# First cross-attention: the second exponential stays in SBUF, and a score bank is released by the clip

### Which function is being tuned?

```python
b, n, _ = latents.shape                      # 8 batches, 64 latents, 256 wide
s = context.shape[1]                         # 1024 context rows
lat = layer_norm(latents, ln_lat_g, ln_lat_b)
ctx = layer_norm(context, ln_ctx_g, ln_ctx_b)
q = (lat @ Wq).reshape(b, n, HEADS, DHEAD).transpose(0, 2, 1, 3)   # 16 heads of 64
kv = ctx @ Wkv
k, v = jnp.split(kv, 2, axis=-1)
...
k = apply_rope(k, cos[None, None], sin[None, None])
attn = jnp.einsum('bhnd,bhsd->bhns', q, k) * DHEAD ** (-0.5)
attn = jnp.clip(attn, -11.0, 11.0)
attn = jax.nn.softmax(attn, axis=-1)
out = jnp.einsum('bhns,bhsd->bhnd', attn, v)
return out.transpose(0, 2, 1, 3).reshape(b, n, INNER) @ Wo + bo
```

### What does the change do?

Three edits. The second exponential is written over its argument in SBUF (`clipped`), where it went to the score bank in PSUM. The subtraction reads it from there, so that both of its inputs now lie in SBUF. The scores of tile n wait for the clip of tile n-2 where they waited for its subtraction; and the clip no longer waits for the exponential of tile n-2 (VectorE's own order puts it behind the subtraction of that tile).

```diff
@@ exponentials, ScalarE
             nc.scalar.activation(p_hi[n % NH][:], clipped[n % 2][:], ACT.Exp, scale=DH ** -0.5)
-            nc.scalar.activation(score_ps[t % 2], clipped[n % 2][:], ACT.Exp, scale=DH ** -0.5).then_inc(exp_done, 1)
+            nc.scalar.activation(clipped[n % 2][:], clipped[n % 2][:], ACT.Exp, scale=DH ** -0.5).then_inc(exp_done, 1)
@@ clip, VectorE
             dve.wait_ge(score_mm, n + 1)
-            if n >= 2:
-                dve.wait_ge(exp_done, n - 1)
             nc.vector.tensor_scalar(clipped[n % 2][:], score_ps[t % 2], top, -top, ALU.min, ALU.max).then_inc(clip_done, 1)
@@ split, VectorE
-            nc.vector.tensor_tensor(out=p_lo[n % NH][:], in0=score_ps[t % 2], in1=p_hi[n % NH][:].bitcast(F32),
+            nc.vector.tensor_tensor(out=p_lo[n % NH][:], in0=clipped[n % 2][:], in1=p_hi[n % NH][:].bitcast(F32),
                                     op=ALU.subtract).then_inc(p_split, 1)
@@ score, TensorE
             if n >= 2:
-                pe.wait_ge(p_split, n - 1)
+                pe.wait_ge(clip_done, n - 1)
```

### What did one profiled run look like?

One profiled execution on the slowest core, in us unless ns is written; L12 is line 12 of the kernel. 1 busy time (PEld: TensorE's weight loads), 2 busy tenths in 40 slices (PEclk: granted clock), 3 DMA queues, 4 the chain that ended last, 5 costly groups with the idle time before them and its releaser, 6 DMA issues.

```text
span 769.5 us, 11797 instructions; the slowest of 8 cores (766.8 to 769.5 us)
## 1 busy us (share of the span) xinstructions
PE 729.4 (95%) x4288; PEld 583.0 (76%) x4288; DVE 558.4 (73%) x1099; ACT 407.8 (53%) x715; POOL 227.9 (30%) x256
## 2 busy tenths in 40 slices
PE   2798999999999999999999999999999999999997
PEld 1466788888888888888888888888776366678844
DVE  4678899889969989986997997778466653335323
ACT  3456567775856776675677666575412414221331
POOL 2453244334324334332434433334600100001000
PEclk9998999999999999999999999999999999999999
DMA  8410010020020001002002000006099972899710
GB/s 238 154 56 0 1 56 8 2 62 8 1 62 1 8 8 56 8 8 56 8 0 63 6 3 8 1 9 168 7 284 281 311 217 66 266 280 308 242 56 4
DMA packets 56377, 65.10 MB, mean 85 GB/s; under 512 B 14760, under 2 KB 47992, under 8 KB 56320
## 3 DMA queue, kind: packets, MB, share of 16 engines
q1 hardware_dynamic: 56320, 64.36, 28.1%
HBM read 64.22 MB, written 0.10 MB: 84 GB/s over the span
## 4 chain that ended last, share of the span: by engine, by line
PE 73%; DVE 14%; issue 7%; DMA 2%; ACT 2%; POOL 1%; POOLq 0%; DVEq 0%; SPq 0%; ACTq 0%
PE ps L218 13%; PE ps L220 12%; PE ps L219 12%; PE ps L813 12%; PE ps L1699 3%; PE ps L1722 3%; DVE kcos L605 2%; DVE room L588 2%; PE ps L859 2%; PE ps L162 2%; PE ps L782 2%; PE ps L869 2%; DVE ksin L607 2%; DVE p_lo L624 2%; DVE clipped L616 1%
## 5 line engine op out<-in xcount | busy, mean ns | idle before, releaser
L448 POOL TENSOR_TENSOR keys<-kcos,ksin 128x512 f32<-128x512 f32 x128 | 164.2, 1283 | 306.0 <-DVE ksin L607 306.0
L517 ACT ACTIVATE p_hi<-clipped 128x512 fp32r<-128x512 f32 x128 | 81.3, 635 | 166.8 <-DVE clipped L616 166.8
L813 PEld LDWEIGHTS ps<-qblk,keys 128*128 128x128 f32 x1024 | 133.3, 192 | 14.3 <-POOL keys L448 2.7
L813 PE MATMUL ps<-qblk,keys 128*128 128x128 f32 x1024 | 136.7, 277 | 1.9 <-POOL keys L448 1.8
L616 DVE TENSOR_SCALAR clipped<-ps 128x512 f32<-128x512 f32 x128 | 87.6, 685 | 40.8 <-PE ps L813 40.1
L218 PE MATMUL ps<-zT_hi,wk_hi 128*128 128x512 f32 x256 | 112.7, 440 | 0.3 <-DVE kcos L605 0.2
L218 PE MATMUL ps<-p_hi,z_hi 128*128 128x512 f32 x256 | 102.2, 399 | 5.0 <-DVE p_lo L624 2.7
L605 DVE SCALAR_TENSOR_TENSOR kcos<-ps,kbias,cosT 128x512 f32<-128x512 f32 x128 | 94.9, 741 | 8.3 <-ACT ksin L509 8.0
L219 PE MATMUL ps<-zT_lo,wk_hi 128*128 128x512 f32 x256 | 100.5, 393 | 0.0
L220 PE MATMUL ps<-p_hi,z_lo 128*128 128x512 f32 x256 | 100.5, 392 | 0.0
L220 PE MATMUL ps<-zT_hi,wk_lo 128*128 128x512 f32 x256 | 100.4, 392 | 0.0
(11 more groups left out here) (334 smaller groups left out, 974.8 us busy)
## 6 DMA issues: line engine op xcount, KB each, us to landing
columns<-in_ctx_T SPq DMA_DIRECT2D x8, 1024.0 KB, 10.4
context<-in_ctx SPq DMA_DIRECT2D x8, 1024.0 KB, 13.8
e_up<-in_L_ffn_W SPq DMA_DIRECT2D x8, 1024.0 KB, 15.7
e_down<-in_L_ffn_W SPq DMA_DIRECT2D x8, 1024.0 KB, 15.2
room<-in_ctx SPq DMA_DIRECT2D x7, 1024.0 KB, 6.8
e_up<-in_L_ffn_w SPq DMA_DIRECT2D x8, 512.0 KB, 9.5
e_down<-in_L_ffn_w SPq DMA_DIRECT2D x8, 512.0 KB, 13.1
spiral_w<-in_L_attn_w SPq DMA_DIRECT2D x2, 1024.0 KB, 10.5
```

The source lines that it names most:

```text
L448: nc.gpsimd.tensor_tensor(out=keys[u % 2][:, t % HALF, (t // HALF) * HS:(t // HALF + 1) * HS], in0=kcos[t % 2][:], in1=ksin[t % 2][:], op= ...
L517: nc.scalar.activation(p_hi[n % NH][:], clipped[n % 2][:], ACT.Exp, scale=DH ** -0.5)
L813: last = nc.tensor.matmul(score_ps[t % 2][:, j * P:(j + 1) * P], keys[u % 2][:, j, t * P:(t + 1) * P], qblk[u % 2][:, j].rearrange("p a n ...
```

### How long did it take before?

| | before |
|---|---|
| median of 3 runs | 771.59 us (770.61 to 771.97) |
| profiled execution: its time, its span | 771.27 us, 769.5 us |
| spans of the cores | 766.8 to 769.5 us |
| TensorE matmul busy | 729.4 us, 95% |
| VectorE, ScalarE, GpSimd busy | 558.4, 407.8, 227.9 us |
| clip, L616, out of PSUM, 128 times | mean 685 ns |
| rounded exponential, L517, into SBUF | mean 635 ns |
| second exponential, L518, into PSUM | mean 587 ns |
| subtraction for p_lo, L624 | mean 684 ns |
| kcos, L605 (PSUM and SBUF inputs) | mean 741 ns |
| ksin, L607 (two SBUF inputs) | mean 754 ns |
| key addition on GpSimd, L448 | mean 1283 ns |

### Did it help?

New time over old: 1.0118, so slower.

The changed kernel took 780.1 and 780.9 us, beside 770.6 to 772.0 us before: a ratio of 1.0118, 95% interval 1.0094 to 1.0143, about 9.1 us slower.

What follows compares the result with a forecast made beforehand. The prediction took TensorE to bound the stage up to the last unit; there +0.4, +0.35 and some +0.3 us summed to about +1.1 us, giving 772.7 us, range 771.0 to 779.0.

Steps and rivals of the forecast that it cites:

- TensorE bounds the stage: Up to the last unit, TensorE is busy 59.37 of 60 us, so the wait taken from the scores returns no time.
- the subtraction keeps its place: On VectorE beside GpSimd's key addition, the subtraction was to start first still and stay near 0.69 us.
- a delay of the addition by 0.45 us: GpSimd's key addition was to start about 0.45 us later, beside a subtraction with two SBUF inputs.
- The lead of the subtraction: The subtraction's 0.16 us start ahead of the key addition was to shrink to some 0.13 us through the longer second exponential.
- The feared opposite order: GpSimd first on every tile: subtraction held about 1.2 us, 115 tiles costing about 70 us, 840 us; no chance given.
- one of about 1 us behind a query block: Once a unit, a subtraction finding GpSimd's query block first is held about 1 us, mostly covered by TensorE's queue.
- 0.4 for the late last addition: In the last unit, the chain leaves the delayed last key addition: +0.4 us.
- 0.35 for the exponentials: In the last unit, the second exponential into SBUF takes 0.05 us more, 7 times: +0.35 us.
- 0.3 for holds by small operations on GpSimd: In the last unit, GpSimd's small operations hold VectorE: some +0.3 us.

### Why was the prediction wrong?

**The cause.** The kernel took 780.5 us where it had taken 771.5, because a longer instruction on GpSimd holds VectorE several times in a row. Since the change the VectorE subtraction has two SBUF inputs. Beside it GpSimd's key addition, which starts 0.15 us later, takes 1.66 us instead of 1.28. Some VectorE instructions behind the subtraction also collide with GpSimd: the normalisations of the next context, the addition of the output bias, and `z_lo`, the remainder of the rounded context. They are then held until that later end, some 0.4 us longer each time. The stage runs 16 units of 8 tiles, and the normalisations stand in the last three tiles of odd units. In an odd unit three or four such holds follow each other, VectorE enters the next unit 1.2 to 1.6 us later, and TensorE runs dry there. At six such boundaries this costs 8.0 of 9.1 us, and at three of them 0.45 us more in the tile before. With only the subtraction's input changed, the kernel before took about 779.6 us (ratio 1.0109); with its additions merely begun 0.42 us later behind two memsets, it took 779.98 us.

**The pace of the stage.** The prediction said that TensorE bounds the stage, so that the wait removed from the scores gives nothing back. Nothing came back. But "TensorE is busy 59.37 of 60 us" was read as cover for every delay of VectorE. In the same row VectorE stood at 56.02 us, which the prediction noted without drawing on it, and before the change TensorE already had a longer gap at three of the boundaries (4.5 us where 3.63 us is the pace).

**Who is held.** Right: the subtraction keeps its place and its 0.68 us, and GpSimd is the one that waits. Predicted was a delay of the addition by 0.45 us; it ended 0.38 us later. The lead of the subtraction did not shrink to 0.13 us as predicted; it is 0.16 us in the median, before and after. The feared opposite order (GpSimd first on every tile, 840 us) happened on no ordinary tile. The Trainium skill says in "SBUF — State Buffer", section "Who interferes with whom", that a VectorE instruction with two SBUF inputs contends with a GpSimd instruction that reads SBUF, and that issue order decides who blocks. The traces agree: 1.28 us became 1.66 us with one operand moved from PSUM to SBUF, and returned to 1.28 us when it was moved back. Where a query block of GpSimd started 0.09 us ahead, it was VectorE's `ksin` that was held: it took 1.51 us, where the median is 0.74.

**The step that failed: what waits for a late addition.** The prediction took the 0.45 us as free except for the last addition of the stage. It counted no later VectorE instruction that would be held by the longer addition: its only hold before the last unit was one of about 1 us behind a query block, and that TensorE's queue was to cover for the most part. The trace of before held the warning: three normalisations directly behind a subtraction took 1.63 us, of which the first took 0.98 us where an unhindered one takes 0.40. Of all 48 between 95 and 480 us, before and after the change (ns, least, median and greatest):

```profile
L588 DVE TENSOR_SCALAR room<-room,ctx_mv,ctx_rstd x48: 400/403/995, 120.1 to 446.8; 128x256 f32<-128x256 f32 x48
...
L588 DVE TENSOR_SCALAR room<-room,ctx_mv,ctx_rstd x48: 398/402/1390, 122.0 to 456.6; 128x256 f32<-128x256 f32 x48
```

The first normalisation behind a subtraction ended 0.15 us after GpSimd's addition, all 18 times in both traces and 18 times again in the kernel with the two memsets. So their end was set by GpSimd's end, not by their own work. Why an instruction with only one full-sized SBUF input is held at all, no run here shows. Move the addition and they move with it:

```profile
127.29 0.68 DVE L624 TENSOR_TENSOR p_lo<-ps,p_hi 128x512 fp32r<-128x512 f32 x1
127.44 1.28 POOL L448 TENSOR_TENSOR keys<-kcos,ksin 128x512 f32<-128x512 f32 x1 [2.79 <-DVE ksin L607]
127.89 1.63 DVE L588 TENSOR_SCALAR room<-room,ctx_mv,ctx_rstd 128x256 f32<-128x256 f32 x3
129.45 0.68 DVE L616 TENSOR_SCALAR clipped<-ps 128x512 f32<-128x512 f32 x1
...
133.72 0.47 PE L218 MATMUL ps<-p_hi,z_hi 128*128 128x512 f32 x1 [0.63 <-ACT mix L529]
```

That was the kernel before; here is the changed one at the same tiles:

```profile
130.01 0.68 DVE L622 TENSOR_TENSOR p_lo<-clipped,p_hi 128x512 fp32r<-128x512 f32 x1
130.17 1.67 POOL L448 TENSOR_TENSOR keys<-kcos,ksin 128x512 f32<-128x512 f32 x1 [2.80 <-DVE ksin L607]
...
130.61 2.02 DVE L588 TENSOR_SCALAR room<-room,ctx_mv,ctx_rstd 128x256 f32<-128x256 f32 x3
...
132.56 0.68 DVE L614 TENSOR_SCALAR clipped<-ps 128x512 f32<-128x512 f32 x1
...
135.65 1.07 ACT L529 COPY mix<-ps 128x512 f32<-128x512 f32 x2
...
136.86 0.47 PE L218 MATMUL ps<-p_hi,z_hi 128*128 128x512 f32 x1 [1.24 <-ACT mix L529]
```

From the end of the addition to the start of the clip it is 0.73 and 0.72 us (128.72 to 129.45, and 131.84 to 132.56; the two traces' clocks start apart). That is the fixed tail of work behind GpSimd. Against the tile's first score matmul the clip starts 0.39, 0.78 and 1.16 us later than before at tiles 6 and 7 of unit 3 and tile 0 of unit 4: one hold per tile. Units 1, 5 and 9 have a fourth hold, the output bias, two SBUF inputs at tile 1, and the boundaries behind them lose 1.47 us, not 1.2.

**How a lag on VectorE reaches TensorE.** The late clip makes ScalarE's exponentials late. In ScalarE's order the copy of the finished unit (`mix`) stands behind them, and TensorE may not start the next unit's product before that copy. This is the wait in the last row above, 1.24 us, 0.63 before. At three of the six boundaries, in units 2, 6 and 10, TensorE also waits some 0.55 us for a late `kcos`, which frees the bank of its next key projection. All of TensorE's waits between 80 and 530 us, first before the change, then after it (us in total, times, longest):

```profile
PE ps L218 <- ACT mix L529: 1.9, 3, 0.6
...
PE ps L218 <- ACT mix L529: 6.6, 6, 1.2
PE ps L218 <- DVE kcos L605: 1.6, 3, 0.6
```

In the chain of waits of the changed kernel the path runs through the normalisations, and no wait for finished keys stands on it:

```profile
261.82 0.62 DVE room L588
...
263.13 0.72 DVE room L588 x2
263.86 0.61 DVE clipped L614
...
265.03 0.61 ACT clipped L518
...
267.35 0.60 ACT mix L529
267.95 0.14 issue
268.08 0.47 PE ps L218
```

Lags inside a unit cost nothing: TensorE has work for them. In the odd units they aren't paid off there either, since VectorE has hardly any idle time in those tiles. Moving the normalisations between the clip and `kcos` cut the cost of the change from 9.1 to about 3 us with the additions still at 1.66 us. So keys that are finished late can by themselves account for no more than those 3 us.

**The last unit.** Predicted was +1.1 us in three terms: 0.4 for the late last addition, 0.35 for the exponentials, 0.3 for holds by small operations on GpSimd. Measured was about +0.65 us, from the clip of the last tile before that unit to the last subtraction (22.80 us before, 23.46 after, means of the eight cores). The late addition accounts for some 0.35 us of it, close to the forecast. The exponential grew by 0.03 us a tile, not 0.05, about 0.25 us. The small operations held one subtraction by 0.04 us (0.73 us) and hardly any other, not for some 0.3 us in all. So the first term was right, the other two too large, and the whole is a fourteenth of the loss.

**The query blocks.** The prediction put 1 us a unit on a subtraction that finds a query block on GpSimd first. What is held there is not the subtraction but `ksin`: behind each of the six boundaries it took 1.5 us, where none took more than 1.14 us before, since the query block itself starts later, behind the late addition. It is one more hold of the same kind at the boundary.

### What carries over to other kernels?

When an operand moves from PSUM to SBUF on VectorE beside a busy GpSimd, count not only the two instructions that collide. Look for every VectorE instruction whose duration varies with GpSimd's (0.40 us alone, 0.98 us beside it): it ends when GpSimd ends, and inherits any delay there. An engine at 56 of 60 us may have no slack to repay a lag before the next point at which the bounding engine depends on it; so sum the holds from one such point to the next, not one by one.

### What did the runs show of the hardware?

- A held GpSimd addition keeps its recorded start (0.15 us behind the subtraction) and shows the hold as a longer duration, 1.66 us for 1.28. A longer GpSimd row can be a wait.
- The in-place exponential, SBUF to SBUF, took 0.617 us on average, less than the 0.634 us of the rounded one from the same tile into another, and 0.030 us more than into PSUM.
- VectorE's subtraction of 512 columns took 0.685 us with two SBUF inputs and 0.684 us with one in PSUM.
- Among operations of a few columns on GpSimd that take 0.2 us, back to back every 0.27 us, the subtraction with two SBUF inputs took 0.69 to 0.73 us: so small operations hold it hardly at all. The one that started during such a subtraction mostly took about 0.5 us instead of 0.2.
- Across the 18 places of each trace, a normalisation behind the subtraction ended 0.15 us after GpSimd's addition, whether the addition was 1.28 us long, 1.66 us long, or begun 0.42 us later.
